# Four-layer sequence model on one core: the drive products of the state-space scan are issued one step ahead

**Profile.** The page is one execution under the profiler, slowest core; times in us unless marked ns, Lnnn a source line. Parts: engine busy times, 40 slices in busy tenths (PEclk is TensorE's granted clock), DMA queues, the critical chain, the costliest instruction groups (busy, mean ns, idle before and its releaser), DMA issues. The chain is left out here.

```text
span 2624.8 us, 48915 instructions
## 1 busy us (share of the span) xinstructions
PE 2320.2 (88%) x17037; PEld 1626.2 (62%) x17037; DVE 1907.8 (73%) x4315; ACT 1511.8 (58%) x3369; POOL 1327.8 (51%) x1271
## 2 busy tenths in 40 slices
PE   5869899999999988889999979888986998999797
PEld 2555656565656566567777746556663776777655
DVE  5998989898999997166766557777756555566545
ACT  6768787877878774333333334445444666765522
POOL 2796969696968785143233224444444232331411
PEclk7969998999999988899999979999867999898798
DMA  6545444444444443110000243332202000000300
GB/s 204 163 137 159 127 150 139 145 155 133 155 127 157 125 149 93 28 50 1 1 1 1 35 92 61 69 66 52 50 2 75 16 22 18 18 22 18 110 15 9
DMA packets 139462, 206.74 MB, mean 79 GB/s; under 512 B 24482, under 2 KB 59427, under 8 KB 139091
## 3 DMA queue, kind: packets, MB, share of 16 engines
q1 hardware_dynamic: 137234, 200.73, 26.8%
q0 software_dynamic: 960, 2.62, 0.3%
q10 hardware_dynamic: 1024, 0.26, 0.1%
HBM read 161.29 MB, written 14.68 MB: 67 GB/s over the span
## 5 line engine op out<-in xcount | busy, mean ns | idle before, releaser
L427 POOL TENSOR_TENSOR ma_seen<-ma_state,ma_cs 128x1024 f32<-128x1024 f32 x256 | 601.9, 2361 | 215.9 <-DVE ma_state L1071 207.7
L1071 DVE TENSOR_TENSOR_SCAN ma_state<-ma_decay,ma_last,ma_drive 128x512 f32<-128x512 f32 x512 | 630.0, 1265 | 19.8 <-ACT ma_decay L916 16.0
L1058 DVE TENSOR_TENSOR ma_drive<-ma_weight,ma_bs 128x512 f32<-128x512 f32 x512 | 325.8, 682 | 27.2 <-ACT ma_weight L903 27.2
L916 ACT ACTIVATE ma_decay<-ma_dt,ma_a_neg 128x512 f32<-128x512 f32 x512 | 338.7, 710 | 0.7 <-DVE ma_dt L1135 0.6
L647 PEld LDWEIGHTS ma_acc<-ident,ma_seen 128*128 128x128 f32 x2048 | 254.4, 151 | 132.3 <-issue 65.5
L647 PE MATMUL ma_acc<-ident,ma_seen 128*128 128x128 f32 x2048 | 286.8, 291 | 46.3 <-POOL ma_seen L427 46.2
L2138 ACT ACTIVATE sw_prob<-sw_turned 128x512 f32<-128x512 f32 (+1 forms) x256 | 135.5, 581 | 194.2 <-PE sw_turned L2028 176.8
L2200 DVE CUSTOM_DVE_ANT_0 sw_score<-sw_score,both_band 128x256 f32<-128x256 f32 (+1 forms) x512 | 197.6, 448 | 67.2 <-PE sw_score L2014 56.2
L104 POOL TENSOR_TENSOR moe_h_low<-both_V,light_wqkv 128x512 fp32r<-128x512 f32 x80 | 104.9, 1311 | 247.5 <-DVE light_wqkv L100 240.1
L1936 POOL TENSOR_SCALAR_AFFINE_SELECT sw_prob<-sw_prob 128x512 f32<-128x512 f32 x128 | 83.9, 655 | 230.1 <-ACT sw_prob L2138 230.1
L1660 DVE TENSOR_TENSOR both_V<-both_V,moe_up 128x512 f32<-128x512 f32 x80 | 55.0, 688 | 120.6 <-PE moe_up L1449 75.4
(11 more groups left out here) (591 smaller groups left out, 5777.6 us busy)
## 6 DMA issues: line engine op xcount, KB each, us to landing
ma_bs<-bc_rows SPq DMA_DIRECT2D x256, 256.0 KB, 3.3
ma_cs<-bc_rows SPq DMA_DIRECT2D x256, 256.0 KB, 3.3
ma_h<-kept_taps SPq DMA_DIRECT2D x28, 256.0 KB, 6.0
both_wide<-both_kh SPq DMA_DIRECT2D x28, 192.0 KB, 4.6
both_wide<-both_qh SPq DMA_DIRECT2D x20, 256.0 KB, 4.6
x_rows<-X SPq DMA_DIRECT2D x1, 4096.0 KB, 14.2
light_rows<-li_y SPq DMA_DIRECT2D x32, 128.0 KB, 1.7
out_dram<-li_o SPq DMA_DIRECT2D x32, 128.0 KB, 1.8
```

The lines of the kernel that those rows point to most:

```text
L427: g.tensor_tensor(out=seen[n % RR][:, :, :], in0=state[n % SR][:, :, :], in1=each(cs[n % CR][:, :], 2), op=ALU.mult).then_inc(S["seen_full ...
L916: a.activation(decay[s % DR][:, :], dt[:, m, :], ACT.Exp, scale=a_neg[:, m, k:k + 1]).then_inc(S["decay_done"], 1)
L1058: v.tensor_tensor(out=drive[mm][:, :], in0=weight[mm][:, :], in1=bs[n % CR][:, :], op=ALU.mult).then_inc(S["drive_done"], 1)
L1071: v.tensor_tensor_scan(state[n % SR][:, mm, :], decay[s % DR][:, :], drive[mm][:, :], last[:, k, m:m + 1], ALU.mult, ALU.add).then_inc(S[" ...
```

**Timings so far.**

| what | value |
|---|---|
| median of 3 runs | 2605.49 us (2603.55 to 2626.54) |
| the profiled execution's own time | 2626.54 us |
| its span | 2624.8 us |
| VectorE busy | 1907.8 us (73%) |
| TensorE busy | 2320.2 us (88%) |
| ScalarE busy | 1511.8 us (58%) |
| GpSimd busy | 1327.8 us (51%) |
| drives, line 1058 | 512, 682 ns each |
| scans, line 1071 | 512, 1265 ns each |
| VectorE busy from 100 to 500 us | 376.68 us of 400 |
| VectorE busy from 500 to 940 us | 409.22 us of 440 |

**Computes.**

```python
# x seen as 4096 tokens; D_INNER = 512 channels, D_STATE = 16
dt = softplus(einsum('blr,dr->bld', dt, dt_proj_w) + dt_proj_b)
A = -exp(A_log)
def step(s, inp):
    d, u_i, b_i, c_i = inp
    s = s * exp(d[..., None] * A) + (d * u_i)[..., None] * b_i[:, None, :]
    y = einsum('bdn,bn->bd', s, c_i)
    return (s, y)
_, ys = lax.scan(step, s0, inputs)
```

**Modification.** In place of both drives and then both scans of a pair, VectorE now issues drive s+1 ahead of scan s, for every step s; drive 0 stands ahead of the loop. The wait for the spread row moves into `drives`. The other waits and all buffers stay as they are.

```diff
-            def bs_came(n):
-
-                dve.wait_ge(b_in[n % CR], 16 * (n // CR + 1))
-
             def drives(s):
 
                 n, mm = divmod(s, 2)
                 i, q = divmod(n, Q)
                 h = q // NS
+                if mm == 0:
+                    dve.wait_ge(b_in[n % CR], 16 * (n // CR + 1))
                 if q % NS == 0:
                     dve.wait_ge(S["w_moved"], 2 * (2 * i + h) + mm + 1)
                 since(dve, "scan_done", s - 1)
...
                 for q in range(Q):
                     for mm in range(2):
-                        drives(2 * (Q * i + q) + mm)
-                    for mm in range(2):
-                        if mm == 1 and Q * i + q + 1 < Q * GROUPS:
-                            bs_came(Q * i + q + 1)
-                        scans(2 * (Q * i + q) + mm)
+                        s = 2 * (Q * i + q) + mm
+                        if s + 1 < 2 * Q * GROUPS:
+                            drives(s + 1)
+                        scans(s)
                         if one and (q, mm) == (2, 0):
                             gate(i - 1, 1)
...
             first_dt(0)
             first_dt(1)
-            bs_came(0)
+            drives(0)
             for i in range(GROUPS):
                 body(i)
```

**After the run.** The kernel now needs 1.4% more time.

The changed kernel took 2637.91 us (median of 5, 2637.44 to 2652.55) against 2605.49 us (median of 5 as well), a ratio of 1.0135 with the interval [1.0098, 1.0171]: slower by 32 us, where 67 us were forecast. The profiled span grew only from 2624.8 to 2633.6 us, because single executions of the kernel before fall into two groups (19 of them later: 2604.8 to 2609.8 and 2619.8 to 2624.4) and the profiled one, 2626.54 us, belongs to the upper; the difference lies behind the last scan, where the change does not act (1592.0 us from its start to the end of the span before, 1570.0 us after).

The account below looks back on a forecast made before the run. The prediction took VectorE to bound the state-space stage: 70 us for neighbour waits plus 14 at half-group boundaries less 17 as ScalarE catches up, 67 us over 2605.5, gives 2673 us, range 2640 to 2705 us.

Parts of the forecast that it names:

- VectorE sets the time of the scan stage: State-space stage, first 950 us or so: VectorE repeats two drives and two scans without idle time, 3.54 us a round.
- a wait on the neighbour costs 0.12 to 0.18 us a drive: State-space stage: each drive waits for the scan just ahead of it; 59 to 88 us in all, 70 likely.
- single dependent operations ahead of the loop: Lines 1135 and 1137: starts 0.10 and 0.04 us after the awaited operation's end; an independent one starts 0.07 us before.
- some 490: State-space stage: the drives, of 512, claimed to have nothing but the awaited scan ahead of them.
- the boundaries between halves cost 14 us more: Half-group boundaries: one scan (1.18 us) less is done before the first drive waits for moved weights, 14 us more.
- a slower VectorE would take 17 us back: State-space stage: a slower VectorE lets ScalarE catch up, taking some 17 us off the added time.
- the 27.2 us for the weights: Half-group boundaries, kernel before: the first drive waits for the moved weights, 27.2 us in 12 waits.
- predicted net 3 us (17 less 14): State-space stage: 17 us taken back as ScalarE catches up, less 14 us more waiting at half-group boundaries.

**Why the prediction had the way right and the size too large.**

The main cause of the measured 32 us: with the drives issued one step ahead and only two drive buffers, each drive waits for the end of the very scan ahead of it on VectorE. With a third buffer in PSUM, and so a wait on the scan two back, the same order took 2607.5 us (1.0011 times before); with two buffers and all else alike it took 2639.24 us, and its scan stage lasted 1020.4 us in place of 987.8 us.

That VectorE sets the time of the scan stage: right. The stage (first to last scan) grew by 30.8 us, the medians by 32.4 us.

That a wait on the neighbour costs 0.12 to 0.18 us a drive, 59 to 88 us in all, 70 likeliest: right in kind, somewhat small. The price was read from single dependent operations ahead of the loop. One round of two drives and two scans shows it: 3.54 us before, 3.89 us after. The total is 78.7 us, the growth of the stage plus the waits that vanished, within the 59 to 88 us. Of the drives 465 stand right behind a scan, where some 490 were reckoned with; and the prediction had no term for their records becoming longer, 698 ns in place of 682 ns, about 8 us in all. The spread of the price has a reason that the prediction passed over: the drive with a second wait, for the spread row, follows 0.10 us after the scan, the one with a single wait 0.03 us. With the row's wait put back ahead of the scan both followed after 0.03 us and the stage was 6.3 us shorter. The trace of the kernel before already hinted at it: ahead of the loop the operation with two waits followed after 0.10 us, the one with a single wait after 0.04 us.

The Trainium skill, page "Perfetto Trace Analysis", section "DVE / Act Engine Instruction (TENSOR_ADD, Activation, etc)", says that the next instruction may begin to prefetch once its predecessor has finished executing, while the recorded end and the semaphore come only when the write is acknowledged. The traces fit this: 0.08 us of overlap without a wait on the neighbour, 0.03 to 0.10 us of gap with one. The Trainium skill, page "VectorE: DVE Perf Modes", section "The DRAIN you can't avoid", says of chained copies that the semaphore costs nothing extra. Here a wait on the neighbour costs time: with the order of before kept and only the waits made stricter, a round rose from 3.54 to 3.82 us. The measurement decides.

That the boundaries between halves cost 14 us more, since one scan less is done before the wait for the weights: about right for that wait, but the stage did not pay it. In the old order with neighbour waits VectorE waited 2.7 us for the weights, in the new order at the same round of 3.82 us it waited 12.8 us, 10.1 us more; with three buffers the difference to before was 11.5 us, if the waits without a named releaser are put down to the weights. But with three buffers 10.3 us less was waited at the gate (where VectorE takes up TensorE's sums) and for the spread rows, so that the new order by itself left the stage as long as before, 987.8 against 987.6 us.

That a slower VectorE would take 17 us back: this is the term that failed, by its size. The waits of VectorE in the stage fell from 54.0 us in the kernel before to 6.1 us in the changed one, by 47.9 us; in the pair that differs in the buffers alone they fell from 55.2 us with three to 8.3 us with two, by 46.9 us. The prediction looked only at the 27.2 us for the weights and took part of them, and left out 16.0 us for the decays, 7.1 us for TensorE's sums at the gate and 3.7 us for the spread rows. They came from engines that were less busy than VectorE and late at certain points only: from 100 to 940 us, in the kernel before, VectorE was busy for 94% of the time, TensorE for 89%, ScalarE for 79%. A round longer by 0.3 us over 256 rounds gives them that time; this reason is argued, but the run with the old order and stricter waits shows that slowness alone is enough: 4.6 us of waits were left. For 10 of the 47.9 us, at the gate and for the spread rows, the new order is enough too, as the kernel with three buffers shows. With 47.9 us in place of the predicted net 3 us (17 less 14), and 78.7 us in place of 70, the sum is 30.8 us in place of 67. The median so fell 2 us below the range that began at 2640 us; the ratio of 1.0135 puts it at 2640.7 us, on its edge.

**What to carry to other kernels.**

On one engine, leave at least one independent operation between a producer and the consumer that waits for it. Issuing one step ahead with only two buffers removes that operation; it wants a third buffer, and here even with one it gained nothing (2607.5 us). When an engine that sets the pace is made slower by a little in each round, add up all its waits on other engines in that stage, of whatever releaser: they are what can be given back, and here 89% were. Put a second wait on an instruction that isn't bound by its neighbour: moving the wait for the spread row so made the stage 6.3 us shorter.

**What the runs showed of the hardware.**

A tensor_tensor on VectorE of 128x512 f32 lasted 0.66 to 0.70 us with one input in PSUM, whatever GpSimd did at the time. With both inputs in SBUF it lasted 0.68 us with GpSimd idle and 1.66 us when started in the middle of GpSimd's multiply (49.70 us, GpSimd from 48.16 to 50.81), ending 0.55 us after GpSimd did. Over the stage drives took 1183 to 1254 ns on the mean in place of 698, and GpSimd's multiply 2674 to 2772 ns in place of 2361. The Trainium skill, page "SBUF — State Buffer", section "SBUF: two separate sides", calls the ports that the two share an exclusive lock, under which the second to start is blocked until the first has finished. The trace agrees in the main: the drive ended 0.55 us after GpSimd did, a little less than its 0.68 us alone. ScalarE's move of the weights into PSUM, which looks like a needless copy, is what keeps VectorE clear of this: with the weights moved into SBUF instead, and one matrix of the MLP left out to make room, the changed kernel with two buffers took 2881.58 us instead of 2637.91 us, and its scan stage lasted 1263.9 us instead of 1018.4 us.
